# Turning a chunk's fourth piece in two halves of rows, and refilling each half of the slot by itself

## The diff under test

The transpose of the fourth piece of each chunk becomes two instructions, row groups 0 to 7 and 8 to 15 of the 16; the first raises a new semaphore `rows_turned`, the second `piece_turned`. Each refill of a slot becomes two parts, of the same row groups: the first waits for `rows_turned`, the second for `piece_turned`. Each band's 1024 KB is thus two DMAs of 512 KB, and `raw_in` counts twice as many.

```diff
+    ROW_GROUPS = GROUPS // HALVES
@@ chunk_count
-        return CHUNK_INC * (CHUNKS // RAW * t + q // RAW + (1 if q % RAW else 0))
+        return HALVES * CHUNK_INC * (CHUNKS // RAW * t + q // RAW + (1 if q % RAW else 0))
@@ SyncE (sp); ScalarE's load_part is the same with ACT_BANDS
-            def load_chunk(t, q):
-                slot = q % RAW
+            def load_part(t, q, k):
+
+                slot, groups = q % RAW, slice(k * ROW_GROUPS, (k + 1) * ROW_GROUPS)
                 for h in SP_BANDS:
-                    sp.dma_start(raw[LANES * h:LANES * (h + 1), slot, :, :],
-                                 adj_v[h, t, :, :, q * COLS:(q + 1) * COLS]).then_inc(raw_in[slot], 16)
+                    sp.dma_start(raw[LANES * h:LANES * (h + 1), slot, groups, :],
+                                 adj_v[h, t, :, groups, q * COLS:(q + 1) * COLS]).then_inc(raw_in[slot], 16)
 
             def next_chunk(t, q):
 
+                sp.wait_ge(rows_turned, CHUNKS * t + q - RAW + 1)
+                load_part(t, q, 0)
                 sp.wait_ge(piece_turned, PIECES * t + PIECES_CHUNK * (q - RAW + 1))
-                load_chunk(t, q)
+                load_part(t, q, 1)
@@ VectorE, turn
-                nc.vector.transpose(dst, src).then_inc(piece_turned, 1)
+                if k == PIECES_CHUNK - 1:
+
+                    nc.vector.transpose(dst[:, 0:ROW_GROUPS], src[:, 0:ROW_GROUPS]).then_inc(rows_turned, 1)
+                    nc.vector.transpose(dst[:, ROW_GROUPS:], src[:, ROW_GROUPS:]).then_inc(piece_turned, 1)
+                else:
+                    nc.vector.transpose(dst, src).then_inc(piece_turned, 1)
@@ ScalarE (act)
             def next_chunk(t, s, last):
 
                 q, k = divmod(s, PIECES_CHUNK)
-                if k == PIECES_CHUNK - 1:
+                if k == PIECES_CHUNK - 1 and not (last and q + RAW >= CHUNKS):
+                    wrap = q + RAW >= CHUNKS
+                    act.wait_ge(rows_turned, CHUNKS * t + q + 1)
+                    load_part(t + 1 if wrap else t, (q + RAW) % CHUNKS, 0)
                     act.wait_ge(piece_turned, PIECES * t + s + 1)
-                    if q + RAW < CHUNKS:
-                        load_chunk(t, q + RAW)
-                    elif not last:
-                        load_chunk(t + 1, q + RAW - CHUNKS)
+                    load_part(t + 1 if wrap else t, (q + RAW) % CHUNKS, 1)
```

More of the change, by code:

```diff
@@ L185, in gated_graph_layer @@
         piece_turned = sem("piece_turned")
+        rows_turned = sem("rows_turned")
         high_done = sem("high_done")
@@ L291, in _ @@
             await_split()
-            load_chunk(0, 1)
+            load_part(0, 1, 0)
+            load_part(0, 1, 1)
             load_rows(0)
@@ L518, in await_split, with load_part @@
                 act.wait_ge(x_low_done_pool, QUARTERS)
-            def load_chunk(t, q):
-                slot = q % RAW
+            def load_part(t, q, k):
+                slot, groups = q % RAW, slice(k * ROW_GROUPS, (k + 1) * ROW_GROUPS)
                 for h in ACT_BANDS:
-                    act.dma_start(raw[LANES * h:LANES * (h + 1), slot, :, :],
-                                  adj_v[h, t, :, :, q * COLS:(q + 1) * COLS]).then_inc(raw_in[slot], 16)
+                    act.dma_start(raw[LANES * h:LANES * (h + 1), slot, groups, :],
+                                  adj_v[h, t, :, groups, q * COLS:(q + 1) * COLS]).then_inc(raw_in[slot], 16)
             def next_chunk(t, s, last):
                 q, k = divmod(s, PIECES_CHUNK)
-                if k == PIECES_CHUNK - 1:
+                if k == PIECES_CHUNK - 1 and not (last and q + RAW >= CHUNKS):
+                    wrap = q + RAW >= CHUNKS
+                    act.wait_ge(rows_turned, CHUNKS * t + q + 1)
+                    load_part(t + 1 if wrap else t, (q + RAW) % CHUNKS, 0)
                     act.wait_ge(piece_turned, PIECES * t + s + 1)
-                    if q + RAW < CHUNKS:
-                        load_chunk(t, q + RAW)
-                    elif not last:
-                        load_chunk(t + 1, q + RAW - CHUNKS)
+                    load_part(t + 1 if wrap else t, (q + RAW) % CHUNKS, 1)
             def round_high(t, s, first):
```

## The program it belongs to

```python
agg = adj @ x
msg = relu(agg @ W_msg.T + b_msg)
i_r, i_z, i_n = split(msg @ W_ih.T + b_ih)
h_r, h_z, h_n = split(x @ W_hh.T + b_hh)
r = sigmoid(i_r + h_r); z = sigmoid(i_z + h_z); n = tanh(i_n + r * h_n)
out = layernorm(x + (1 - z) * n + z * x)
```

## The kernel as it stood

| | |
|---|---|
| measured, median of 3 (lowest to highest) | 903.09 us (900.75 to 904.58) |
| profiled execution: time, span | 902.19 us, 900.4 us |
| PE busy; granted clock | 863.4 us, 96%; 0.99 |
| DVE busy | 785.8 us, 87% |
| POOL busy | 785.6 us, 87% |
| ACT busy | 615.1 us, 68% |
| transposes (L348) | 256, 2291 ns each, 581.7 us |
| rounding to high (L545) | 256, 1596 ns each, 408.5 us |
| refills of `raw`, a DMA of 1024 KB | 126 on SyncE's queue, 12.6 us to landing; 126 on ScalarE's, 13.4 us |
| moved over the span | 281.67 MB, 313 GB/s |

### Its profile

The page is one execution under the profiler, slowest core; times in us unless marked ns, Lnnn a source line. Parts: engine busy times, 40 slices in busy tenths (PEclk is TensorE's granted clock), DMA queues, the critical chain, the costliest instruction groups (busy, mean ns, idle before and its releaser), DMA issues.

```text
span 900.4 us, 12353 instructions
## 1 busy us (share of the span) xinstructions
PE 863.4 (96%) x3372; PEld 624.8 (69%) x3372; DVE 785.8 (87%) x738; ACT 615.1 (68%) x647; POOL 785.6 (87%) x330
## 2 busy tenths in 40 slices
PE   4789999999999999999999999999999999999996
PEld 2467677767777776777777777777767777777774
DVE  3698898988989898897989989898988989899793
ACT  1366767767777777777677776777767686777773
POOL 3579899888999999899998989999898998989982
PEclk9889999999999999999999999999999999999998
DMA  9999999999999999999999999999999999999920
GB/s 258 350 348 338 305 323 334 303 332 332 308 331 356 336 296 333 340 304 329 320 333 316 343 323 312 354 335 343 308 314 336 300 353 315 342 322 340 332 90 24
DMA packets 151740, 281.67 MB, mean 313 GB/s; under 512 B 5031, under 2 KB 18734, under 8 KB 151726
## 3 DMA queue, kind: packets, MB, share of 16 engines
q1 hardware_dynamic: 78454, 144.98, 50.2%
q10 hardware_dynamic: 73272, 136.52, 45.6%
HBM read 277.29 MB, written 4.19 MB: 313 GB/s over the span
## 4 chain that ended last, share of the span: by engine, by line
PE 79%; DVE 7%; POOL 6%; DMA 3%; issue 3%; ACTq 1%; ACT 0%; POOLq 0%; DVEq 0%
PE ps_odd L794 9%; PE ps_even L794 9%; PE ps_odd L782 9%; PE ps_odd L783 9%; PE ps_even L782 9%; PE ps_even L783 9%; PE ps_odd L777 8%; PE ps_even L777 8%; POOL low L700 6%; DVE turned L348 4%; DMA raw<-in_adj 2%; PE ps_m L834 1%; DVE low L356 1%; DMA raw<-in_x 1%; PE ps_n L801 1%
## 5 line engine op out<-in xcount | busy, mean ns | idle before, releaser
L700 POOL TENSOR_TENSOR low<-turned,high 128x1536 fp32r<-128x1536 f32 (+1 forms) x256 | 754.3, 2965 | 84.1 <-PE ps_odd L794 33.0
L348 DVE STREAM_TRANSPOSE turned<-raw 128x2048 f32<-128x2048 f32 x256 | 581.7, 2291 | 84.2 <-DMA raw<-in_adj 80.0
L545 ACT ACTIVATE high<-turned 128x1536 fp32r<-128x1536 f32 (+1 forms) x256 | 408.5, 1596 | 182.1 <-POOL low L700 102.0
L782 PE MATMUL ps_even<-high,x_low 128*128 128x512 f32 x384 | 194.7, 507 | 0.6 <-ACT high L545 0.6
L782 PE MATMUL ps_odd<-high,x_low 128*128 128x512 f32 x384 | 193.5, 504 | 0.0
L555 ACT ACTIVATE ps_high<-high 128x512 f32<-128x512 f32 x192 | 115.5, 601 | 68.6 <-DVE low L356 65.5
L783 PE MATMUL ps_even<-high,x_high 128*128 128x512 f32 x384 | 152.4, 397 | 0.0
L783 PE MATMUL ps_odd<-high,x_high 128*128 128x512 f32 x384 | 150.9, 393 | 0.0
L356 DVE TENSOR_TENSOR low<-turned,ps_high 128x512 fp32r<-128x512 f32 x192 | 124.6, 649 | 2.7 <-PE ps_odd L794 1.9
L794 PE MATMUL ps_odd<-low,x_high 128*128 128x512 f32 x384 | 109.2, 392 | 0.2 <-POOL low L700 0.2
L794 PE MATMUL ps_even<-low,x_high 128*128 128x512 f32 x384 | 109.3, 393 | 0.0
(11 more groups left out here) (145 smaller groups left out, 601.7 us busy)
## 6 DMA issues: line engine op xcount, KB each, us to landing
raw<-in_adj SPq DMA_DIRECT2D x126, 1024.0 KB, 12.6
raw<-in_adj ACTq DMA_DIRECT2D x126, 1024.0 KB, 13.4
rows<-in_x SPq DMA_DIRECT2D x16, 256.0 KB, 10.3
out<-work SPq DMA_DIRECT2D x15, 256.0 KB, 9.4
raw<-in_x SPq DMA_DIRECT2D x8, 256.0 KB, 9.2
raw<-in_x ACTq DMA_DIRECT2D x8, 256.0 KB, 10.2
raw<-in_adj ACTq DMA_DIRECT2D x4, 512.0 KB, 13.6
raw<-in_adj SPq DMA_DIRECT2D x4, 512.0 KB, 13.3
```

The costliest lines, as they stand in the source:

```text
L348: nc.vector.transpose(dst, src).then_inc(piece_turned, 1)
L545: nc.scalar.activation(highs[s % HALVES][:, 0:n * ROWS], turned[:, s % RING, 0:n, :].rearrange("p b r -> p (b r)"), ACT.Copy).then_inc(hig ...
L700: nc.gpsimd.tensor_tensor(lows_of[s % HALVES][:, 0:n], turned[:, s % RING, :, :].rearrange("p b r -> p (b r)")[:, 0:n], highs[s % HALVES][ ...
L782: nc.tensor.matmul(ps[:, :], x_block(x_low, x_low_last, s, b), rhs, start=False, stop=False)
```

## On the chip

Slower: a run takes 1.6% more time than it did.

The changed kernel takes 916.46 us (915.21 to 930.04, 6 runs) against 902.08 us for the kernel before in the same runs: ratio 1.0163, 95% interval 1.0132 to 1.0194. The run of 930.04 us was in the chip's slower state, and the ratio leaves it out. The profiled execution has 917.29 us and a span of 915.5 us, 15.1 us more than before, at the same granted clock (0.993, before 0.99). The change makes the kernel 1.6% slower, outside the forecast range.

A forecast was written before the change was run, and what follows sets the result against it. The prediction took TensorE to bound the kernel where the change acts. From 903.1 us it took 1 us of stalls and added 0.3 us of VectorE and ScalarE delay, giving 902.4 us, range 899 to 906 us.

The forecast's parts named there:

- TensorE bounds the kernel, with 5.4 us of waits: In the row tiles, TensorE's matmuls run end to start, 53.2 us a tile; TensorE waits only 5.4 us, for VectorE subtractions.
- The ring of four turned pieces: Ahead of TensorE, it was to keep VectorE's 64.3 us of waits for adjacency data from reaching TensorE.
- Data lands up to 1 us earlier and VectorE's wait shrinks by half: At refills, half asked for about 1.15 us earlier; VectorE's 64.3 us shrinks perhaps by half, 1 us counted as gain.
- The cost of the second transpose: On VectorE, a second instruction was estimated at 0.1 us per chunk, 6 us in all.
- The delay of ScalarE: On ScalarE's queue, two more issues take 0.93 us a chunk; where ScalarE awaits the turn, the high part starts as before.
- the rival: ScalarE late to the fourth piece by 0.93 us, a tenth of 58 us reaching TensorE: 909 us; slower side's chance 0.09.
- the sum: Whole kernel: 903.1 less 1 us of stalls, plus 0.3 us of VectorE and ScalarE delay, gives 902.4 us.

## Afterwards

### Why the prediction was wrong

**The main cause.** The change brings the same bytes in twice as many DMAs, eight of 512 KB for a chunk in place of four of 1024 KB, and by the medians that alone costs about two thirds of the loss (the runs do not tell the number of the DMAs from their size). With twice the DMAs, none of them early, the transposes whole and the start of ScalarE's rounding not held up, the kernel took 912.07 us against 902.79 (ratio 1.0116, 1.0063 to 1.0169); the changed kernel has 916.46 against 902.08 (1.0163, 1.0132 to 1.0194). With no computing at all and two chunks in flight, a chunk took 11.35 us in DMAs of 512 KB and 11.03 us in DMAs of 1024 KB. The Trainium skill, in "DMA: Bandwidth & Descriptors", section "Rules for kernel authors", names at least 1 MiB per DMA for the most bandwidth; the loads alone agree, with 379 GB/s in DMAs of 1024 KB and 369 in DMAs of 512 KB. The remaining 5 us lies within what the two intervals leave open; the second transpose (1.3 us between two runs that differ by it, within noise), the early issue and the longer waits for ScalarE's rounding are the candidates, and no run separates them.

**"TensorE bounds the kernel, with 5.4 us of waits" was the step that failed.** Its matmuls do stand nearly end to start, but the loading of the data set the pace too. A slot was free, its refill landed 15.12 us later, was first touched 0.38 us after that and was turned in 10.90 us. This loop of 26.4 us for two chunks is the 13.17 us a chunk, 52.7 us a tile, at which the kernel ran, and in 38 of 47 chunks the first transpose began within 0.3 us of the landing. TensorE's own need is estimated at 51.8 us a tile, the 52.7 less the waits of its weight loads (12.9 us over 14.4 tiles). The prediction took 53.2 us, read from one tile, for TensorE's time alone. So a small wait of TensorE bounds what can be won, not what can be lost: whatever lengthens the loop lengthens the kernel. The ring of four turned pieces, which was to keep late data from TensorE, did not: the waits of the weight loads went from 12.9 to 29.1 us, 16.2 us for a span that grew by 15.1. The 5.4 us were also only part of the waits, as they are those of the matmuls alone.

**"Data lands up to 1 us earlier and VectorE's wait shrinks by half" failed.** The first issue did come 1.12 us earlier. The last byte landed 15.36 us after the slot was free instead of 15.12, and VectorE's wait for `adj` grew from 64.3 to 73.1 us. In three runs with the same split DMAs, none of them early, the last landing is at 15.37 to 15.47 us, so the early start gave back 0.1 us at most. On average a slot came free 1.96 us before the next chunk landed, so the early half was asked for while the engines still brought the chunk that VectorE needed next. The gaps in the rate were filled in the stretch that was looked at (102 and 63 GB/s became 216 and more), but the rate beside them fell in part from near 370 to between 332 and 341. How much an early start can take is shown with one queue early alone: the other queue's DMAs landed in 14.8 us and the early one's in 10.1, and the kernel took 1016.76 us. The Trainium skill, in "DMA: Bandwidth & Descriptors", section "Queues, rings and completion order", has each DMA engine take turns between the queues that it has work for. This trace does not show such turns at the start of a refill: the late queue moved nothing for 3.1 us with its four DMAs issued, while the early one ran at 203 to 216 GB/s. What held it is not shown. With both queues early together nothing of the kind was seen.

**The cost of the second transpose was nearly right.** 0.1 us a chunk was the estimate, with no row behind it; the two halves take 1.23 and 1.20 us against 2.29, 0.14 us more, and the chunk's turning grew by 0.06 us.

**The delay of ScalarE was small, as forecast, and the rival was not what happened.** The rival had ScalarE 0.93 us late to the fourth piece and gave 909 us. The first two issues do fall into the transpose: the rounding starts 1.47 us after it, against 1.34 before (medians). The weight loads waited 5.4 us for the rounding, though, against 1.6 before, more than the 0.3 us that the sum had for VectorE and ScalarE together. The rival's mechanism is real elsewhere: three small copies that put the rounding at 2.41 us, with the transfers untouched, made 914.12 us of 902.79.

**The term that was missing** is the transfer time of twice as many DMAs. The sum priced their issue on ScalarE (0.93 us a pair) and put their transfer at nothing, without a reason. With twice the DMAs and nothing else changed in the computing, each refill landed 0.24 us later. That counts once in a loop of two chunks, so 0.12 us a chunk, 7 us over 62 refills, and the span of that run grew by 8.3 us. In the changed kernel the landing is later by the same 0.24 us, but the chunks follow each other 0.24 us further apart (13.41 us against 13.17), 15 us in all. Beyond the transfers, the turning (0.06 us a loop) and the time from landing to first transpose (0.08 us a loop) are longer too; what makes the second half of the step stays open.

### What to carry to other kernels

When a load is cut in parts to start it sooner, price the parts first: count the DMAs, and add up the loop of slot free, landing, use and free again. If that loop gives the pace at which the kernel runs, here 13.17 us a chunk, an added DMA lengthens the kernel even where the busiest engine hardly waits. Check where the last byte lands, not when the first is asked for. Give two queues the same work at the same time, and read TensorE's waits at its weight loads.

### What was not expected of the hardware

- One queue, all four bands on it and two chunks in flight, moved 216 GB/s; two queues moved 379. The Trainium skill, "DMA: Bandwidth & Descriptors", section "Issuing engines are not separate DMA queues", says that issuing from several engines only saves the time of issuing. The measurement differs and decides here: a chunk took 19.37 us on one queue and 11.03 us on two, while an issue takes about 0.5 us.
- An early start of 1.1 us on one queue alone cost 106 to 116 us (1007.44 and 1016.76 us against 901.1). One queue then worked alone for 5.0 to 5.4 us of each chunk instead of 1.8, and the late queue stood still for about 3 us with its DMAs issued.
- In the two runs that delayed ScalarE's rounding of the fourth piece, 0.67 us of delay cost 0.3% (0.1 to 0.6) and 1.07 us cost 1.6% (0.9 to 2.3).
